# Expert output products as high and low parts in a single-pass format, with attention's buffers shared

## The diff under test

The output product also goes over to float32r. ScalarE rounds the activations (`a_hi`) and the output weights (left half of `w2_x`), and VectorE subtracts to get the low parts (`a_lo`, right half of `w2_x`). One matmul of `a_hi` with both halves of `w2_x` side by side (384 columns) and one of `a_lo` with the high half (192 columns) replace each float32 matmul; VectorE then adds the right half of the PSUM bank to the weighed left half (`finish`). The raw output weights have one buffer now. The hidden weights are split in four pieces in place of two, and the orders on the three engines are rearranged. To make room, `hold1`, `gos`, `decay` and `ed` of attention share their space with the experts' new buffers.

```diff
-            def silus(e, s0, s1):
...
+            def w2_hi_out(e, u):
+                act.wait_ge(w2_in, 16 * (e + 1) if isinstance(e, int) else in_register(act, 16 * e + 16))
+                need(act, ffn_done, SJ * (e - 1))
+                act.activation(w2_x[u][:, :, 0:D], w2_s[:, :, :], ACT.Copy).then_inc(w2_hi, 1)
...
+            def a_hi_out(e, s):
...
+                act.wait_ge(prod_ready, 8 * e + s + 1)
+                act.activation(a_hi[:, m, sh * MOV:(sh + 1) * MOV], prod[s % 2][:, :], ACT.Copy).then_inc(a_hi_ready, 1)
...
             def act_expert(e, u, last=False):
...
+                weigh(e, u, 2)
+                silu(e, 5)
+                a_hi_out(e, 5)
+                silu(e, 6)
+                if not last:
+                    w2_hi_out(e + 1, 1 - u)
+                a_hi_out(e, 6)
+                silu(e, 7)
+                a_hi_out(e, 7)
                 if not last:
                     z_hi_out(e + 1, 2)
                     z_hi_out(e + 1, 3)
-                    silus(e + 1, 0, 1)
+                    silu(e + 1, 0)
                 for j in range(SJ // 2, SJ):
                     weigh(e, u, j)
...
+            def w2_lo_out(e, u):
+                dve.wait_ge(w2_hi, e + 1)
+                dve.tensor_tensor(w2_x[u][:, :, D:2 * D], w2_s[:, :, :], w2_x[u][:, :, 0:D].bitcast(F32),
+                                  ALU.subtract).then_inc(w2_split, 1)
...
+            def a_lo_out(e, s):
+                cols = slice(s // HC * MOV, (s // HC + 1) * MOV)
+                dve.wait_ge(a_hi_ready, 8 * e + s + 1)
+                dve.tensor_tensor(a_lo[:, s % HC, cols], prod[s % 2][:, :], a_hi[:, s % HC, cols].bitcast(F32),
+                                  ALU.subtract).then_inc(a_split, 1)
+
+            def finish(e, u, j):
+                dve.wait_ge(y_begun, SJ * e + j + 1)
+                dve.scalar_tensor_tensor(yo[u][:, j, :], ps_y[j % 2][0:SP_, D:2 * D], wslot[u][:, j:j + 1],
+                                         yo[u][:, j, :], ALU.mult, ALU.add).then_inc(y_ready, 1)
...
             def dve_expert(e, u, last=False):
...
+                finish(e, u, 2)
+                product(e, 5)
+                a_lo_out(e, 5)
+                if not last:
+                    w_lo_out(e + 1, 1 - u, 3)
+                product(e, 6)
+                a_lo_out(e, 6)
+                if not last:
+                    w2_lo_out(e + 1, 1 - u)
+                product(e, 7)
+                a_lo_out(e, 7)
                 if not last:
                     z_lo_out(e + 1, 1)
-                    products(e + 1, 0, 1)
+                    product(e + 1, 0)
                     slot_values(e + 1, 1 - u)
...
+                for j in range(SJ // 2, SJ):
+                    finish(e, u, j)
...
             def ffn(e, u, j):
                 if j == 0:
-                    pe.wait_ge(w2_in[u], 16 * (half_of(e, u) + 1))
+                    pe.wait_ge(w2_split, e + 1)
                 if j % (SJ // 2) == 0:
-                    pe.wait_ge(a_ready, 8 * e + HC * (j // (SJ // 2) + 1))
+                    pe.wait_ge(a_split, 8 * e + HC * (j // (SJ // 2) + 1))
                 need(pe, y_ready, SJ * e + j - 1)
+                cols = slice(j * SP_, (j + 1) * SP_)
                 for c in range(HC):
-                    mm = pe.matmul(ps_y[j % 2][0:SP_, 0:D], act_h[:, c, j * SP_:(j + 1) * SP_],
-                                   w2_s[u][:, c, :], start=(c == 0), stop=(c == HC - 1))
+                    whole = (ps_y[j % 2][0:SP_, 0:2 * D], a_hi[:, c, cols], w2_x[u][:, c, :])
+                    part = (ps_y[j % 2][0:SP_, 0:D], a_lo[:, c, cols], w2_x[u][:, c, 0:D])
+                    for i, (y_, a_, w_) in enumerate((part, whole) if c == HC - 1 else (whole, part)):
+                        mm = pe.matmul(y_, a_, w_, start=(c == 0 and i == 0), stop=(c == HC - 1 and i == 1))
                 mm.then_inc(ffn_done, 1)

             def pe_expert(e, u, last=False):
                 hidden(e, u, 1, 5)
+                if not last:
+                    turn_rows(e + 1, 1 - u, 0)
                 for j in range(SJ // 2):
                     ffn(e, u, j)
-                hidden(e, u, 5, 6)
-                if not last:
-                    turn_rows(e + 1, 1 - u, 0)
-                hidden(e, u, 6, 8)
+                hidden(e, u, 5, 8)
                 if not last:
                     turn_rows(e + 1, 1 - u, 1)
                     hidden(e + 1, 1 - u, 0, 1)
```

More of the change, by code:

```diff
@@ L162, in build @@
         sd = sb("sd", [P, NT])
-        hold1 = sb("hold1", [P, 2 * NTOK])
-        xnT = hold1[0:HALF, :].rearrange("p (f n) -> p f n", f=2)
         qm = [[sb(f"qm{w}{f}", [HALF, 2, CHUNK]) for f in range(2)] for w in range(2)]
@@ L170, in build @@
         gate = [sb(f"gate{w}", [HALF, 2, CHUNK]) for w in range(2)]
-        decay = sb("decay", [BLK, HEADS, BLK])
-        ed = sb("ed", [BLK, 2, PAIRS, 2 * BLK])
         vp = [sb(f"vp{w}", [BLK, 2 * PAIRS, 4 * HD]) for w in range(2)]
-        gos = sb("gos", [HALF, 2, NTOK])
         ssq = sb("ssq", [P, 2, 2])
@@ L202, in build @@
         base_b = sb("base_b", [P, NT])
-        act_h = hold1[:, 0:HC * CAP].rearrange("p (c n) -> p c n", c=HC)
-        silu_g = [hold1[:, HC * CAP + s * MOV:HC * CAP + (s + 1) * MOV] for s in range(2)]
         wA = sb("wA", [P, 2 * HID])
@@ L212, in build @@
         wB_lo = [sb(f"wB_lo{u}", [P, 2 * HID], F32R) for u in range(2)]
-        w2_s = [sb(f"w2_s{u}", [P, HC, D]) for u in range(2)]
+        w2_s = sb("w2_s", [P, HC, D])
         zin = [sb(f"zin{u}", [P, SJ, ZROW]) for u in range(2)]
@@ L221, in build @@
         yo = [hold0[0:SP_, u * SJ * D:(u + 1) * SJ * D].rearrange("p (j d) -> p j d", j=SJ) for u in range(2)]
+        early = ExitStack()
+        hold1 = early.enter_context(nc.sbuf_tensor("hold1", [P, 2 * NTOK], F32))
+        xnT = hold1[0:HALF, :].rearrange("p (f n) -> p f n", f=2)
+        gos = early.enter_context(nc.sbuf_tensor("gos", [HALF, 2, NTOK], F32))
+        decay = early.enter_context(nc.sbuf_tensor("decay", [BLK, HEADS, BLK], F32))
+        ed = early.enter_context(nc.sbuf_tensor("ed", [BLK, 2, PAIRS, 2 * BLK], F32))
+        early.close()
+        a_hi = sb("a_hi", [P, HC, CAP], F32R)
+        a_lo = sb("a_lo", [P, HC, CAP], F32R)
+        silu_g = [sb(f"silu_g{i}", [P, MOV]) for i in range(2)]
+        prod = [sb(f"prod{i}", [P, MOV]) for i in range(2)]
+        w2_x = [sb(f"w2_x{u}", [P, HC, 2 * D], F32R) for u in range(2)]
         bank = [ctx.enter_context(nc.psum_tensor(f"bank{i}", [P, 512], F32)) for i in range(5)]
@@ L289, in build @@
         we_in = [sem(f"we_in{u}") for u in range(2)]
-        w2_in = [sem(f"w2_in{u}") for u in range(2)]
+        w2_in = sem("w2_in")
+        w2_hi = sem("w2_hi")
+        w2_split = sem("w2_split")
+        prod_ready = sem("prod_ready")
+        a_hi_ready = sem("a_hi_ready")
+        a_split = sem("a_split")
+        y_begun = sem("y_begun")
         rows_in = [sem(f"rows_in{u}") for u in range(2)]
@@ L302, in build @@
         silu_ready = sem("silu_ready")
-        a_ready = sem("a_ready")
         ffn_done = sem("ffn_done")
@@ L321, in col @@
             return cst[0:rows, _C[name]]
+        PIECES = 4
         W_LOADS = 15
@@ L376, in load_weights @@
             def load_weights(e, u):
-                need(sp, w_split, 2 * e)
+                need(sp, w_split, PIECES * e)
                 sp.dma_start(wA[:, :], w13T[bass.ds(e * D, P), :]).then_inc(we_in[u], 16)
@@ L381, in load_weights @@
                                  w13T[bass.ds(e * D + P, TAIL), :]).then_inc(we_in[u], 16)
-                need(sp, ffn_done, SJ * (e - 1))
-                sp.dma_start(w2_s[u][:, :, :],
-                             w2T[bass.ds(e * HID, HID), :].rearrange("(c p) d -> p c d", p=P)).then_inc(w2_in[u], 16)
+                need(sp, w2_split, e)
+                sp.dma_start(w2_s[:, :, :],
+                             w2T[bass.ds(e * HID, HID), :].rearrange("(c p) d -> p c d", p=P)).then_inc(w2_in, 16)
             def load_rows(e, u):
@@ L632, in w_hi_out, with silu @@
                     need(act, u_done, 8 * (e - 1))
-                hi, raw, nw = ((wA_hi[u], wA, nwA), (wB_hi[u], wB, nwB))[i]
-                act.activation(hi[:, :], raw[:, :], ACT.Copy, scale=nw[:, bass.ds(e, 1)]).then_inc(w_hi, 1)
-            def silus(e, s0, s1):
[L637 to L640, removed]
+                hi, raw, nw = ((wA_hi[u], wA, nwA), (wB_hi[u], wB, nwB))[i // 2]
+                cols = slice(i % 2 * HID, (i % 2 + 1) * HID)
+                act.activation(hi[:, cols], raw[:, cols], ACT.Copy, scale=nw[:, bass.ds(e, 1)]).then_inc(w_hi, 1)
+            def w2_hi_out(e, u):
+                act.wait_ge(w2_in, 16 * (e + 1) if isinstance(e, int) else in_register(act, 16 * e + 16))
+                need(act, ffn_done, SJ * (e - 1))
+                act.activation(w2_x[u][:, :, 0:D], w2_s[:, :, :], ACT.Copy).then_inc(w2_hi, 1)
+            def silu(e, s):
```

(99 more changed lines are left out.)

## What the kernel has to compute

```python
buf = jnp.zeros((E * cap + 1, Dx), x.dtype).at[safe].set(x_rep)
buf = buf[:-1].reshape(E, cap, Dx)
z = 2.0 * buf
z = z * jax.lax.rsqrt(jnp.mean(z * z, axis=-1, keepdims=True) + EPS)
z = z * norm_w[:, None, :]
gu = jnp.einsum('ecd,ehd->ech', z, w13)          # D = 192 -> 2 x 512
g, u = jnp.split(gu, 2, axis=-1)
y = buf + ALPHA * jnp.einsum('ech,edh->ecd', jax.nn.silu(g) * u, w2)   # 512 -> D = 192
```

## The kernel as it stood

| | |
|---|---|
| median of 3 executions | 405.5 us (403.68 to 410.62) |
| profiled execution, its own time | 405.4 us |
| profiled execution, span | 403.4 us |
| mean granted TensorE clock | 0.941 |

### Profiler output for the unedited kernel

The page is one execution under the profiler, slowest core; times in us unless marked ns, Lnnn a source line. Parts: engine busy times, 40 slices in busy tenths (PEclk is TensorE's granted clock), DMA queues, the critical chain, the costliest instruction groups (busy, mean ns, idle before and its releaser), DMA issues.

```text
span 403.4 us, 8676 instructions
## 1 busy us (share of the span) xinstructions
PE 356.1 (88%) x2988; PEld 317.1 (79%) x2988; DVE 186.7 (46%) x605; ACT 163.3 (40%) x411; POOL 147.9 (37%) x140
## 2 busy tenths in 40 slices
PE   5799999999999999973029999999999999999970
PEld 5799866777677677662019999999999999999960
DVE  0446583538547745955714334344443433343110
ACT  0150343444645556524515344443544443443320
POOL 2011191001460540775500443434444444443451
PEclk9999999999999999985557999999999999999995
DMA  6955992000011111111198738394757657422231
GB/s 209 268 185 161 357 343 57 2 2 2 22 62 41 32 52 41 52 52 41 60 186 252 157 62 190 38 205 60 149 124 139 133 109 154 65 27 22 23 32 18
DMA packets 37153, 42.19 MB, mean 105 GB/s; under 512 B 9571, under 2 KB 31171, under 8 KB 37123
## 3 DMA queue, kind: packets, MB, share of 16 engines
q1 hardware_dynamic: 26271, 32.55, 28.3%
q0 software_dynamic: 8640, 8.06, 13.3%
q10 hardware_dynamic: 2212, 1.19, 1.3%
HBM read 26.56 MB, written 15.22 MB: 104 GB/s over the span
## 4 chain that ended last, share of the span: by engine, by line
PE 86%; DMA 5%; issue 2%; DVE 2%; POOL 2%; ACT 1%; SPq 0%; POOLq 0%; DVEq 0%; ACTq 0%
PE bank L1190 20%; PE trio L1200 16%; PE bank L1014 8%; PE bank L1047 8%; PE trio L1190 7%; PE bank L1066 6%; PE bank L1092 5%; PE trio L1081 5%; PE bank L1106 4%; PE bank L1172 3%; PE bank L1060 3%; DMA hold<-xT 2%; PE bank L1108 2%; DMA zin<-slots 2%; PE trio L1024 1%
## 5 line engine op out<-in xcount | busy, mean ns | idle before, releaser
L486 POOL DMA_INDIRECT out<-hold,si x48 | 76.6, 1596 | 119.1 <-ACT hold L647 100.8
L1200 PE MATMUL trio<-w_s,hold 128*120 128x192 f32 x384 | 65.1, 326 | 0.7 <-DVE hold L967 0.7
L1200 PEld LDWEIGHTS trio<-w_s,hold 128*120 128x120 f32 x384 | 62.7, 183 | 1.0 <-DVE hold L967 1.0
L967 DVE TENSOR_TENSOR hold<-hold,trio 128x360 f32<-128x360 f32 x32 | 16.9, 527 | 72.5 <-PE trio L1190 72.5
L640 ACT ACTIVATE hold<-bank 128x360 f32<-128x360 f32 x64 | 30.2, 472 | 37.8 <-PE bank L1190 36.5
L1014 PE MATMUL bank<-wT_s,hold 128*128 128x192 f32 x216 | 38.2, 336 | 7.1 <-DMA hold<-xT 7.1
L1014 PEld LDWEIGHTS bank<-wT_s,hold 128*128 128x128 f32 x216 | 36.3, 196 | 8.0 <-issue 5.0
L647 ACT ACTIVATE hold<-trio,wslot 120x192 f32<-120x192 f32 x48 | 20.2, 421 | 55.0 <-PE trio L1200 53.4
L459 POOL DMA_INDIRECT slots<-zrow,slot_at x36 | 36.5, 1014 | 12.1 <-issue 9.5
L774 DVE TENSOR_TENSOR ed<-trio,decay 72x864 f32<-72x864 f32 x32 | 33.7, 1053 | 6.6 <-PE trio L1081 6.4
L1190 PE MATMUL bank<-zA_hi,wA_hi 128*128 128x360 f32 x96 | 35.3, 368 | 1.2 <-DVE zB L937 1.2
(11 more groups left out here) (139 smaller groups left out, 662.7 us busy)
## 6 DMA issues: line engine op xcount, KB each, us to landing
hold<-xT SPq DMA_DIRECT2D x18, 384.0 KB, 3.1
slots<-zin SPq DMA_DIRECT2D x1, 4728.0 KB, 16.5
zin<-slots SPq DMA_DIRECT2D x8, 554.1 KB, 6.3
wA<-w13T SPq DMA_DIRECT2D x8, 512.0 KB, 4.3
wB<-w13T SPq DMA_DIRECT2D x16, 256.0 KB, 5.2
w_s<-w2T SPq DMA_DIRECT2D x8, 384.0 KB, 3.8
zin<-slots SPq DMA_DIRECT2D x8, 180.0 KB, 6.8
out<-h SPq DMA_DIRECT2D x3, 384.0 KB, 2.8
```

The source lines that it names most:

```text
L486: pool.indirect_dma_start(out=out, in_=yo[u][:, j, :], in_offset=None, out_offset=bass.IndirectOffsetOnAxis(ap=si[u][:, j:j + 1], axis=0), ...
L967: dve.tensor_tensor(act_h[:, m, sh * MOV:(sh + 1) * MOV], silu_g[s % 2], ps_u[s % 2][:, 0:MOV], ALU.mult).then_inc(a_ready, 1)
L1200: mm = pe.matmul(ps_y[j % 2][0:SP_, 0:D], act_h[:, c, j * SP_:(j + 1) * SP_], w2_s[u][:, c, :], start=(c == 0), stop=(c == HC - 1))
```

## Measured

The kernel now needs 1.9% more time.

The changed kernel takes 412.3 us, the median of 4 executions (411.5 to 413.35), against 404.8 us for the kernel before (403.68 to 410.62, 4 executions): a ratio of 1.0187, 95% interval 1.0167 to 1.0207. It is slower by 1.9%. The forecast was 402 us, in a range up to 409.

A forecast was written before the change was run, and what follows sets the result against it. TensorE was taken to bound the experts: 10 to 13 us saved by cheaper passes, less 8 to 10 us of waits over seven experts and about 1.5 us at the last, expected 2 to 4 us off: 402 us, range 394 to 409.

The forecast's parts named there:

- TensorE bounds the experts, and its passes get shorter: Experts: TensorE is busy 22.18 of 22.18 us, so shorter matmuls shorten the kernel unless something new makes it wait.
- A pair of passes takes 0.26 to 0.27 us, so an expert saves 1.3 to 1.6 us: Output product: 384- and 192-column passes replace 0.325 us float32 matmuls; 24 pairs an expert, 10 to 13 us over eight.
- Block 3 waits 0.7 to 0.9 us: Second half of an expert: step 7's low part comes about 3.0 us after its hidden step; TensorE has 0.62 + 1.64 us.
- Block 5 waits about 0.5 us for a finish: Second half of an expert: block 3's finish queues on VectorE behind row splits, a product and slot values.
- The first half hides its additions: First half of each expert: the added ScalarE and VectorE work should be hidden; no wait was sized there.
- The sum: All experts: 10 to 13 us saved, 8 to 10 given back over seven, about 1.5 at the last; 2 to 4 off.
- The strong other side, 417 us with over 3 us of waits an expert: Both halves of an expert: VectorE, near 16 us busy, falls behind and TensorE waits; slower by over 2% had 0.11.
- The last expert costs about 1.5 us against its own saving: End of the last expert: a longer chain behind its final products costs about another 1.5 us.

## Looking back

### Why the prediction was wrong

The main cause: VectorE, an engine that was not the bottleneck, holds the low parts that TensorE waits for behind other work in its fixed order. In each expert TensorE stands still 0.91 us ahead of output block 3, which costs another 0.26 us behind it, and it waits 0.25 us ahead of block 5 and 0.42 us ahead of block 2, while the new passes save only 1.06 us. With nothing but one 0.95 us instruction of VectorE moved behind the last finish, the time fell from 412.3 to 407.2 us; with the first finish also moved ahead of one low part, to 405.0 us, the time of the kernel before (ratio 1.0009).

- **TensorE bounds the experts, and its passes get shorter.** Right. Without the rounding and the low part of the activations the kernel took 399.4 us, and TensorE was busy 21.39 of 21.39 us in an expert.
- **A pair of passes takes 0.26 to 0.27 us, so an expert saves 1.3 to 1.6 us.** Mis-sized, and the first of the two steps that failed. A pair, 384 and 192 columns, takes 0.281 us: in the kernel without the rounding, blocks of four pairs start 1.12 and 1.13 us apart. That saves 1.06 us an expert, 8.5 us in all and not 10 to 13. The starts of the changed kernel's weight loads (start us, us, what) in block 0 show the two parts:

```profile
315.29 0.18 PEld L1284 LDWEIGHTS trio<-w_x,a_hi 128*120 128x120 f32 x1
315.40 0.18 PEld L1284 LDWEIGHTS trio<-w_x,a_lo 128*120 128x120 f32 x1
315.58 0.18 PEld L1284 LDWEIGHTS trio<-w_x,a_hi 128*120 128x120 f32 x1
315.68 0.18 PEld L1284 LDWEIGHTS trio<-w_x,a_lo 128*120 128x120 f32 x1
315.85 0.18 PEld L1284 LDWEIGHTS trio<-w_x,a_hi 128*120 128x120 f32 x1
```

  The gaps alternate between 0.10 or 0.11 and 0.17 or 0.18 us, 0.28 us for a pair, where columns alone in proportion to the 360-column passes (0.164 us each) give 0.175 and 0.087, 0.262 together. Why the pair takes 0.02 us more than its columns stays open. A saving taken as the difference of two close numbers (0.325 and 0.265) loses a quarter of itself to an error of 0.016.
- **Block 3 waits 0.7 to 0.9 us.** Right, 0.91 us, and by the chain that was named: hidden-weight piece, product 6, output weights' low part, product 7, rounding, low part. What comes with a standstill had no term: the blocks behind it take 0.26 us more (3.73 us in the last expert of the kernel without the rounding, 3.47 where nothing stands still).
- **Block 5 waits about 0.5 us for a finish.** The wait is there, at half that size: the weight load ahead of block 5 waits 0.25 us. By luck this makes up for the missing 0.26, so the second half's waits come to 1.42 us, close to the 1.2 to 1.4 forecast.
- **The first half hides its additions.** Wrong, the second step that failed. Block 2 waits 0.42 us in each expert for block 0's finish, which stands behind two row splits and step 4's low part on VectorE; a finish takes 0.42 us and not 0.35. Putting that finish one place earlier took 2.1 us off.
- **The sum.** 1.3 to 1.6 us saved against 1.2 to 1.4 waited for was forecast; 1.06 against 0.91 + 0.26 + 0.25 + 0.42 = 1.84 was measured, a loss of 0.78, and 22.97 less 22.18 us for an expert is 0.79. Two errors of about 0.4 us each, the saving and block 2, in a difference forecast near zero, times seven experts, make over 5 us. The forecast had also taken the good end of its own terms: 10 to 13 us saved less 8 to 10 and less 1.5 is between 1.5 us lost and 3.5 gained, 1 in the middle, and the 402 us stood 3.5 below the 405.5 known then.
- **The strong other side, 417 us with over 3 us of waits an expert**, had the right sign and named VectorE and both halves, but put the waits well above the 1.84 us measured. What it missed is that it takes no overload: VectorE was busy 16.5 of 23.00 us.
- **The last expert costs about 1.5 us against its own saving.** The chain was right, the size somewhat short. The chain behind its last hidden step, product, rounding and low part in turn, starts the last blocks about 1.8 us after that step (at 394.81 us, the step's end counted as two steps of 1.65 us behind 389.73) where 0.7 us passed before (386.60 to 387.28), 1.1 us more, and a finish of 0.43 us comes behind the last block. Not foreseen was that its block 0 waits too, 0.55 us for step 3's low part, since no row turn stands between. In all, from the seventh expert's block 3 to the end, the changed kernel takes 2.0 us longer.

Two statements of the Trainium skill bear on this. The page "PSUM — Partial Sum Buffer", section "Engine vs sequencer instructions", says that the queues of ScalarE and VectorE are strictly first in, first out; the trace agrees: product 7 starts at 302.7 us, right behind the 0.95 us subtraction, though its hidden step had ended 1.4 us and its silu on ScalarE 1.0 us earlier. "VectorE: DVE Perf Modes", section "The TRN2 errata — SBUF-src ops pay a fixed extra latency per instruction", gives a float32 `tensor_tensor` as (N + 151)/0.96 ns; that makes an estimate of 532 ns for 360 elements and 957 for 768, and the trace has 531 and 952.

### What to carry to other kernels

When work moves from the bottleneck engine to idle ones, lay the new instructions out in the order in which each queue runs them and compare each result's time with the moment at which the bottleneck runs out of other work; average load (here 72% on VectorE) does not tell. An instruction that nobody needs for half a stage belongs behind those that are needed next: moving one such instruction of 0.95 us was worth 5.2 us over the experts. And where the saving is a small difference between two matmul forms, take the new form's time from a trace of a whole block before setting it against waits. A result that goes round three engines has its full length where nothing else is left to run: at the last expert that cost about 2 us.

### What the runs showed of the hardware

- A float32r pass of 384 columns and one of 192 take 0.28 us together (blocks of four such pairs start 1.12 and 1.13 us apart), against 0.325 us for the one float32 matmul of 192 columns that they replace: only some 13% less.
- After a standstill of TensorE, twelve such pairs took 3.73 us, against 3.47 us where it had run on: 0.26 us beyond the idle time that the profile shows.
- Splitting a VectorE `scalar_tensor_tensor` of 1,024 elements (1,278 ns) in two of 512 (746 ns each) adds 0.21 us, and on ScalarE two of 714 ns for one of 1,143 add 0.28 us. With two weight tiles an expert, the pieces add 0.43 us to VectorE and 0.57 us to ScalarE.
- Short waits of TensorE, up to 0.9 us in 23, left the granted clock at 1.00 in the experts' stretches, which is the upper level of 2.4 GHz.
